# A GRU between two feed-forward layers: the loop over tiles written out, and the state's parts written into the tile buffers without copies on GpSimd

## The diff under test

The loop over tiles, and the loop over pieces of the weights, are written out, so that every semaphore value and address is a constant; the extra semaphore increments that stood between waits (`wait_apart`) are gone. `hx`, `hT_steps` and `hT_tile` become two tile buffers `hT[0]`, `hT[1]` of the form of `hT_tile`. VectorE writes the high and low parts of step s straight into columns 16s to 16s+15 of the buffer of its tile. The next step's products read those columns, and the last layer's products read the whole buffer. VectorE waits, at the first step of a tile, until the base product of the tile two before is done.

```diff
-            for c in range(-3, 2):
-                all_slots(c)
-            with engine.Fori(2, TILES - 5) as c:
-                all_slots(c)
-            for c in range(TILES - 5, TILES + 1):
-                all_slots(c)
+            for c in range(-3, TILES + 1):
+                for s in range(STEPS):
+                    slot(c, s)
...
-            with engine.Fori(SUM_PARTS // 2, TURNS // 2) as turn:
-                piece(turn, 0)
-                piece(turn, 1)
+            for p in range(SUM_PARTS, PIECES // 2):
+                piece(p // 2, p % 2)
...
-        hx = sb("hx", [P, KD, 2, B], F16)
-        hT_steps, hT_tile = sb("hT_steps", [P, 2 * KD, STEPS, B], F16), sb("hT_tile", [P, 2 * KD, P], F16)
+        hx_first = sb("hx_first", [P, 2 * KD, B], F16)
+        hT = [sb(f"hT{u}", [P, 2 * KD, P], F16) for u in range(2)]
...
+        def hx(t):
+
+
+            if t < 0:
+                return hx_first[:, :, :]
+            c, s = t // STEPS, t % STEPS
+            return hT[c % 2][:, :, s * B:(s + 1) * B]
+
+        def h_part(t, u):
+            return hx(t)[:, u::2, :]
...
-                wait(dve, hcopy, c * STEPS + s)
-
+                if s == 0:
+                    wait(dve, base_mm, c - 1)
...
-                v.scalar_tensor_tensor(hx[:, :, 0, :], by_chunk(zh[:, :]), 0.5, by_chunk(zn[:, :]), ALU.mult,
+                v.scalar_tensor_tensor(h_part(t1 - 1, 0), by_chunk(zh[:, :]), 0.5, by_chunk(zn[:, :]), ALU.mult,
                                        ALU.subtract).then_inc(hx_hi, 1)
...
-                if R:
-                    pool.wait_ge(hx_ok, c * STEPS + (s + 2))
-                    if s == 0:
-                        wait(pool, htile, count(c, 1))
-                    wait_apart(pool, passed)
-                    g.tensor_copy(hT_steps[:, :, s, :], hx[:, :, :, :].rearrange("p k u b -> p (k u) b"))\
-                        .then_inc(hcopy, 1)
-                if R and s == STEPS - 1:
-                    pool.wait_ge(hcopy, c * STEPS + STEPS)
-                    if L:
-                        pool.wait_ge(base_mm, count(l, 1, 1))
-                    wait_apart(pool, passed)
-                    g.tensor_copy(hT_tile[:, :, :], hT_steps[:, :, :, :].rearrange("p k s b -> p k (s b)"))\
-                        .then_inc(htile, 1)
...
-                    last = mm(out, hT_tile[:, 2 * k + x, :], wl_parts[:, k, begin:begin + n], start=k + w + x == 0,
+                    last = mm(out, hT[l % 2][:, 2 * k + x, :], wl_parts[:, k, begin:begin + n], start=k + w + x == 0,
...
-                    pe.wait_ge(htile, count(l, 1, 1))
+                    pe.wait_ge(hx_ok, (l + 1) * STEPS + 1)
...
-                                      hx[:, k, :, :].rearrange("p u b -> p (u b)"), start=k + u == 0,
+                                      hx(t)[:, 2 * k:2 * k + 2, :], start=k + u == 0,
```

More of the change, by code:

```diff
@@ L64, in count @@
 def count(tile, per_tile, more=0):
[L66 to L70, removed]
+    if tile < 0:
+        return 0
+    if tile >= TILES:
+        return TILES * per_tile
     return tile * per_tile + more
 def wait(engine, sem, value):
-    if not (isinstance(value, int) and value <= 0):
+    if value > 0:
         engine.wait_ge(sem, value)
-def wait_apart(engine, passed):
-    engine.sem_inc(passed, 1)
 def blocked(ap):
@@ L253, in build @@
                              "z_less_one_times_n_ready", "h_ready", "h_high_part", "h_parts_ready"))
-        hcopy, htile = sem("hT_step_copied"), sem("hT_tile_ready")
         x1in_loaded, x1b_done = sem("x1_in_loaded"), sem("x1_bias_ready")
@@ L261, in build, with over_tiles @@
                              "wxa_turned", "wxaT_ready"))
-        passed = sem("passed")
         base_mm, y_mm, y_ok, y_stored = sem("base_mm"), sem("y_mm"), sem("y_ready"), sem("y_stored")
         block = ctx.enter_context(nc.Block())
-        def over_tiles(engine, slot):
-            def all_slots(c):
+        def over_tiles(slot):
+            for c in range(-3, TILES + 1):
                 for s in range(STEPS):
                     slot(c, s)
-            for c in range(-3, 2):
-                all_slots(c)
-            with engine.Fori(2, TILES - 5) as c:
-                all_slots(c)
-            for c in range(TILES - 5, TILES + 1):
-                all_slots(c)
         TURNS = PIECES // 2
@@ L284, in count_piece, with over_pieces @@
             return turn * 2 + (u + more)
-        def over_pieces(engine, piece, sums, attention, slot, ahead=0):
+        def over_pieces(piece, sums, attention, slot, ahead=0):
             for p in range(SUM_PARTS):
@@ L310, in gi_gate @@
         def gi_gate(c, gate):
[L312 to L316, removed]
-            return part.rearrange("p (k n) -> p k n", k=KD)
+            at = (c % 2 * 3 + gate) * D
+            part = gi[:, at:at + D]
+            return part.rearrange("p (k n) -> p k n", k=KD)
+        def hx(t):
[5 more added lines that the diff above has]
+            return hx(t)[:, u::2, :]
         def nothing(step):
@@ L322, in stages @@
         def stages(c):
-            if not isinstance(c, int):
-                return True, True, True, True, True, True
             return tuple(0 <= c + d < TILES for d in (4, 3, 2, 1, 0, -1))
@@ L334, in piece @@
                 wait(sp, w_y, count_piece(turn, u, -1))
-                wait_apart(sp, passed)
                 at = (turn * 2 + u) * P
-                src = ffn_w[at:at + P, :] if isinstance(turn, int) else ffn_w[bass.ds(at, P), :]
-                sp.dma_start(wst[u][:, :], src).then_inc(w_loaded[u], 16)
+                sp.dma_start(wst[u][:, :], ffn_w[at:at + P, :]).then_inc(w_loaded[u], 16)
             def loads(c):
@@ L365, in stores @@
                     sp.wait_ge(y_ok, count(c - 1, 1, 1))
-                    wait_apart(sp, passed)
                     sp.dma_start(rows(out, c - 1), y[:, :]).then_inc(y_stored, 16)
             def rows(dram, t):
-                if isinstance(t, int):
-                    return dram[t * P:(t + 1) * P, :]
-                return dram[bass.ds(t * P, P), :]
+                return dram[t * P:(t + 1) * P, :]
             def slot(c, s):
@@ L376, in slot @@
                     loads(c)
-                    if isinstance(c, int) and c == -4:
+                    if c == -4:
                         load_x_in(0)
-                if s == 4 and (not isinstance(c, int) or c + 5 < TILES):
+                if s == 4 and c + 5 < TILES:
                     load_x_in(c + 5)
-                if isinstance(c, int) and c == -4:
+                if c == -4:
                     if s == 3:
@@ L386, in slot @@
                         sp.dma_start(wih[:, s - 3, :], W_hh[:, s - 3, :]).then_inc(whh_loaded, 16)
-                if isinstance(c, int) and c == -3 and s == STEPS - 2:
+                if c == -3 and s == STEPS - 2:
                     sp.dma_start(wl[:, 1:KD + 1, :], WL).then_inc(wl_loaded, 16)
@@ L394, in slot @@
                     stores(c)
-            over_pieces(sp, piece, nothing, nothing, slot)
-            over_tiles(sp, slot)
+            over_pieces(piece, nothing, nothing, slot)
+            over_tiles(slot)
             sp.wait_ge(y_stored, 16 * TILES)
@@ L433, in piece @@
                 act.wait_ge(w_mm, count_piece(turn, u, 1))
-                nc.scalar.activation(wq[:, bass.ds(turn * 2 + u, 1), :], ps[:, :].bitcast(BF16).unsqueeze(1),
+                nc.scalar.activation(wq[:, turn * 2 + u:turn * 2 + u + 1, :], ps[:, :].bitcast(BF16).unsqueeze(1),
                                      ACT.Copy).then_inc(w_ev, 1)
@@ L529, in others @@
                     act.wait_ge(gi_mm, count(i, 3, g + 1))
-                    if isinstance(c, int) and c == -1:
+                    if c == -1:
                         act.wait_ge(c_dve, 4)
@@ L546, in slot @@
                     nc.scalar.activation(n[:, :], n_pre[:, :], ACT.Tanh, scale=HALF_S_INV).then_inc(n_ok, 1)
-                if isinstance(c, int) and c in (-3, -2, 0):
+                if c in (-3, -2, 0):
                     weights(c, s)
                 others(c, s, Q, F, E, I, L)
-            over_pieces(act, piece, load_x, attention, slot, ahead=1)
-            over_tiles(act, slot)
+            over_pieces(piece, load_x, attention, slot, ahead=1)
+            over_tiles(slot)
         @block.vector
@@ L573, in piece @@
             def piece(turn, u):
-                if not (isinstance(turn, int) and turn == TURNS - 1 and u == 1):
+                if not (turn == TURNS - 1 and u == 1):
                     scales(turn + u, 1 - u)
@@ L709, in gru_weights @@
                     v.tensor_scalar(b_h[:, :], b_h[:, :], S_WH, None, ALU.mult).then_inc(c_dve, 1)
-                    v.tensor_scalar(hx[:, :, 0, :], by_chunk(h[:, :]), S_H, None, ALU.mult).then_inc(hx_hi, 1)
+                    v.tensor_scalar(h_part(-1, 0), by_chunk(h[:, :]), S_H, None, ALU.mult).then_inc(hx_hi, 1)
                     dve.wait_ge(hx_hi, 1)
```

(53 more changed lines are left out.)

## The program it belongs to

```
# layer 0: x (16, 256, 512), rows of 512
attended = softmax over 8 block sums of x ...          # one row, then Wo: proj
u  = layernorm(x_steps + proj) * gamma + beta
x1 = x + mx_linear(silu(mx_linear(u, w_gate)) * mx_linear(u, w_up), w_down)

# layer 1: GRU over 256 time steps, batch 16, D 512
def cell(h, x):
    gi = x @ W_ih + b_ih ; gh = h @ W_hh + b_hh
    r = sigmoid(i_r + h_r) ; z = sigmoid(i_z + h_z)
    n = tanh(i_n + r * h_n)
    return (1 - z) * n + z * h
hs = scan(cell, cond, x1)

# its last layer, on hs: router (top 2 of 16), base and low-rank products
h = silu(hs @ rw1.T + rb1) ; logits = h @ rw2.T + rb2 + gates
out = x1 + hs @ W.T + bias + sum over experts (hs @ A.T) * coeff @ B
```

## The kernel as it stood

| | |
|---|---|
| median of 3 runs | 1940.21 us |
| profiled execution | 1945.7 us, span 1943.9 us |
| TensorE matmul busy | 1646.0 us (85%) |
| VectorE busy | 1597.8 us (82%) |
| ScalarE busy | 664.4 us (34%) |
| GpSimd busy | 654.8 us (34%) |
| mean granted TensorE clock | 0.934 |
| 1000 to 1200 us: PE, DVE, POOL busy | 188.32, 166.65, 68.95 us |

### One profiled run, no edit

The page is one execution under the profiler, slowest core; times in us unless marked ns, Lnnn a source line. Parts: engine busy times, 40 slices in busy tenths (PEclk is TensorE's granted clock), DMA queues, the critical chain, the costliest instruction groups (busy, mean ns, idle before and its releaser), DMA issues. The chain is left out here.

```text
span 1943.9 us, 81883 instructions
## 1 busy us (share of the span) xinstructions
PE 1646.0 (85%) x32972; PEld 1247.0 (64%) x32972; DVE 1597.8 (82%) x5651; ACT 664.4 (34%) x1712; POOL 654.8 (34%) x859
## 2 busy tenths in 40 slices
PE   5422348999999999999999999999999999999976
PEld 2211116777777777777777777777777777778864
DVE  8999987888888888888788888888888888887653
ACT  1111224433333333333333333333333333333331
POOL 4555323333333333333323333333333333332111
PEclk8755569999999999999999999999999999999997
DMA  7413120000000000001000000000000000001000
GB/s 254 147 60 125 51 87 24 25 30 31 30 30 30 30 30 27 12 30 30 30 30 30 30 30 25 30 30 30 30 30 30 30 30 17 22 26 32 27 14 18
DMA packets 35405, 80.45 MB, mean 41 GB/s; under 512 B 4864, under 2 KB 5248, under 8 KB 34688
## 3 DMA queue, kind: packets, MB, share of 16 engines
q1 hardware_dynamic: 28080, 63.09, 9.6%
q10 hardware_dynamic: 6992, 12.13, 1.7%
HBM read 58.43 MB, written 16.78 MB: 39 GB/s over the span
## 5 line engine op out<-in xcount | busy, mean ns | idle before, releaser
L1299 PE MATMUL ps_rn<-hx,whh 128*128 128x32 f16 x16384 | 451.1, 176 | 77.1 <-DVE hx L725 47.5
L1299 PEld LDWEIGHTS ps_rn<-hx,whh 128*128 128x128 f16 x16384 | 430.8, 96 | 124.9 <-DVE hx L725 93.7
L1016 POOL COPY hT_steps<-hx 128x128 f16<-128x128 f16 x256 | 120.0, 469 | 978.7 <-DVE hx L725 978.7
L1192 PE MATMUL ps_gi<-x1T,wih 128*128 128x128 f16 x4608 | 288.6, 219 | 1.2 <-ACT gi L533 1.2
L1192 PEld LDWEIGHTS ps_gi<-x1T,wih 128*128 128x128 f16 x4608 | 270.3, 98 | 25.7 <-issue 1.7
L542 ACT ACTIVATE r_tanh<-r_pre,scale_half 128x64 f32<-128x64 f32 x256 | 89.0, 348 | 563.3 <-DVE r_pre L745 563.3
L1299 PE MATMUL ps_z<-hx,whh 128*128 128x32 f16 x8192 | 244.0, 176 | 0.0
L1299 PEld LDWEIGHTS ps_z<-hx,whh 128*128 128x128 f16 x8192 | 223.4, 96 | 0.0
L533 ACT ACTIVATE gi<-ps_gi,b_i,scale_x 128x128 f32 (+1 forms) x384 | 144.7, 457 | 166.2 <-PE ps_gi L1192 166.2
L1003 POOL TENSOR_TENSOR qf<-f8c,fe 128x512 bf16<-128x512 bf16 x128 | 135.8, 1061 | 119.3 <-DVE f8c L806 102.7
L1125 PE MATMUL ps_gate_up<-wq,qxT 128*128 128x512 bf16 x512 | 144.2, 398 | 32.3 <-issue 19.8
(11 more groups left out here) (197 smaller groups left out, 2765.5 us busy)
## 6 DMA issues: line engine op xcount, KB each, us to landing
wih<-in_x_steps ACTq DMA_DIRECT2D x32, 256.0 KB, 5.4
xin<-in_x_steps SPq DMA_DIRECT2D x32, 256.0 KB, 4.1
xres<-in_x_steps SPq DMA_DIRECT2D x32, 256.0 KB, 4.1
x_dram<-x SPq DMA_DIRECT2D x32, 256.0 KB, 2.8
x_in<-x_dram SPq DMA_DIRECT2D x32, 256.0 KB, 2.8
out_rows<-y SPq DMA_DIRECT2D x32, 256.0 KB, 2.0
wst<-in_ffn_w SPq DMA_DIRECT2D x12, 512.0 KB, 3.2
sg_gs<-in_ffn_w SPq DMA_DIRECT2D x12, 512.0 KB, 3.5
```

What stands on the lines that cost most here:

```text
L1016: g.tensor_copy(hT_steps[:, :, s, :], hx[:, :, :, :].rearrange("p k u b -> p (k u) b"))\
L1192: last = mm(ps_gi[:, j * P:(j + 1) * P], wih_parts[:, k, at:at + P], x1T[:, x, k, :], start=k + w + x == 0, stop=k == KD - 1 and w == 1)
L1299: last = mm(ps[:, (at + j) * 2 * B:(at + j + 1) * 2 * B], whh[:, k, u, gate * D + j * P:gate * D + (j + 1) * P], hx[:, k, :, :].rearrange( ...
```

## Measured

Run time went down by 5.1%.

The changed kernel takes 1841.89 us (median of 4 runs, 1841.39 to 1843.8), the one before 1939.33 us beside it: a ratio of 0.9489, 95% interval 0.9452 to 0.9525. It is 5% faster.

What follows compares the result with a forecast made beforehand. The prediction took TensorE to bound the kernel once the recurrence runs. From 1940 us it took 72 for the tile loop, 6 for the copies and 2 for the end and weight loop: 1860 us, 8 times in 10 between 1844 and 1882.

Steps and rivals of the forecast that it cites:

- The loop, forecast at 72 us: Tiles 2 to 26: writing out 25 looped tiles takes each from 51.34 to 48.46 us, 72 us less in all.
- The copies, forecast at 6 us for 32 tiles: GpSimd's copies in each tile: removing them gives an estimated net gain of 0.2 us a tile, 6 us over 32 tiles.
- one loss and one gain: Loss: gamma and beta inside step 2's chain can hold VectorE (n_pre 0.86 us, mean 0.30). Gain: last layer's coefficients come earlier.
- The end, forecast at 1 us: End of the kernel: the route product no longer waits for the last tile copy, 1.04 us.
- The loop over weight pieces, forecast at perhaps 1 us: Loop over pieces of the weights: writing it out gives perhaps 1 us.
- The way to a slower kernel: GpSimd meets n_pre in each of 256 steps, 0.56 us each: 143 us more, about 2010 us; slower by over 1%: 0.02.

## Review

### Why the prediction was right in direction and too small in size

The main cause of the time saved is that the 25 tiles of the hardware loop are written out. With both loops written out and everything else kept, copies too, the kernel took 1867.68 us against 1944.79 us beside it, 77 of some 100 us. The rest, 23 us by the ratios and 26 us by the medians, came with the removal of the copies. The forecast of 1860 us was 18 us too high: it had 6 us for that removal and 1 us for the end of the kernel, and 72 us for the loop over tiles.

**The loop, forecast at 72 us: right, 77 measured.** The forecast compared 25 looped tiles (51.34 us each) with a written tile of the same trace (48.46 us). Written out alone, the tiles took 48.24 us. What is paid for is mainly the return to the start of the loop: in the kernel before, the 24 tiles with a return took 51.44 us on average and the last one, which has none, 48.94 us. That is 2.5 us a return, some 60 of the 77 us. With two tiles in a turn the kernel took 1907.03 us, a return again cost 2.5 us, and TensorE waited on "issue" at the returns alone, 1.30 and 0.78 us in one turn. The other 0.4 to 0.7 us of a looped tile is there without a return too; that points at the values in registers, which no run takes alone. The two instruction queues together moved 5.23 MB before, 5.41 MB with 12 turns and 4.92 MB with everything written out. So the looped kernel, whose program holds 25 of the tiles only once, fetched its instructions again in each turn; the bytes do not grow with the number of returns. The Trainium skill, "Runtime: NRT & Kernel Launch", section "Instruction fetch mechanics", says that prefetch is sequential and a taken branch to a far target stalls until the target is fetched; the bytes and the waits agree, though no run shows the fetch itself ending a wait.

**The copies, forecast at 6 us for 32 tiles: the step that failed, as the term was mis-sized.** The prediction took 0.2 us a tile of net gain from GpSimd's new timing. Removing the copies gave 23 to 26 us. The tile period fell from 48.24 us written out with copies to 47.57 us without, 0.67 us a tile, which is 17 us of the 27 between the two profiled spans. Some 9 us more lie from tile 27 on, mostly in the step of wxa, the product of the last layer's low-rank part with its coefficients: in tiles 29, 30 and 31 it went from 7.55, 7.77 and 7.55 us to 5.27, 5.08 and 5.94; the granted clock of the first two rose there as well, from 0.96 and 0.92 to 1.00. The forecast had named one loss and one gain. GpSimd's two operations that apply gamma and beta of the norm do start inside step 2's chain now, and cost there: step 2 went from 5.01 to 5.69 us. The coefficients do come earlier: step 6 fell from 6.35 to 5.65 us. What it had not named is that gamma and beta, in leaving step 3, free VectorE's rn and n_pre there: step 3 fell from 6.51 to 5.90 us.

**Why the copies cost, though they were off the path.** It took the wait for the state and the copy's own time together. With GpSimd waiting for each step and copying nothing the kernel took 1839.88 us; with copies that wait for nothing, 1841.65 us; with both, 1860.82 us. With the waits and just two small copies a tile, behind steps 2 and 5, it took 1858.21 us. The wait puts GpSimd's work right behind the state. By itself it already held n_pre, VectorE's sum ahead of the tanh, at 0.95 us in place of 0.23 in step 3, and wxa at 1477 ns on average against 958; but it also kept gamma and beta out of step 2, which is why it cost nothing in all. A copy behind the wait pushed that work later still. Behind step 2 it had the beta operation meet rn, VectorE's product that goes into that sum: rn took 0.64 us in place of 0.21, and step 3 went from 6.07 us with the waits alone to 6.51. Behind step 5 it made the coefficients late, 20.3 us of waits in all against 13.4, and step 6 went from 5.92 to 6.27 us. The Trainium skill, "SBUF — State Buffer", section "SBUF: two separate sides", says that VectorE and GpSimd share a pair of ports by an exclusive lock, taken by a VectorE operation in a two-port mode, or by one with two inputs in SBUF against a GpSimd one that reads SBUF. The traces agree for two inputs: rn (0.64 us) and n_pre (0.97 us) have two such inputs and end with the GpSimd operation beside them, while r_half, which reads PSUM, took 0.23 us under the same gamma operation. The clip (1.31 us) and fe (0.87 us) have one input and were held too; no run shows in which mode they ran.

**The end, forecast at 1 us: right in kind.** In the last tile of the written-out kernel with copies, the route product starts at 1847.62 us, 1.74 us after the state's last operation starts at 1845.88. In the kernel with waits and copies of a constant, which reads the buffers directly, it is 0.28 us (1839.78 after 1839.50), as it is in the changed kernel (1820.97 after 1820.69). That is 1.5 us. The loop over weight pieces, forecast at perhaps 1 us, gave about 0.5 us.

**The way to a slower kernel, n_pre held in every step, about 2010 us: did not happen.** GpSimd, no longer in step with the state, did not meet n_pre in every step: in the changed kernel it is held in none of those on the trace, and its mean went down from 296 to 225 ns.

Left open: the kernel with waits and copies of a constant stays some 6 us below the one that copies the state itself (0.0033 x 1940). 1.5 us of it is the end, and about 3 us the tile period, 48.11 against 48.24 us; whether the buffers or the copies' exact times make that difference, no run separates.

### What to carry to other kernels

Where a trace holds both the looped and the written form of a stage, the difference of their periods is the price of the loop; here 3.1 us a looped tile, of which 2.5 us go with each return, so fewer and longer turns buy most of it. Compare too the last pass of the loop, which no return follows: it separates the return from the rest. Idle time on a helper engine does not make its work free: look for the operations of the critical engine whose mean lies above their minimum, and at what the helper ran then. Size that term step by step, each step of a tile against its neighbour, since a gain in one step and a loss in another need not cancel.

### What the runs showed that was not expected

A wait and a copy, each free alone (1839.88 and 1841.65 us), cost 19 to 21 us together, and two copies of some 0.4 and 0.6 us a tile cost nearly as much as nine. The kernel with GpSimd still waiting for each step has the shortest tile of all, 47.35 us against 47.57 us: gamma and beta then stay out of step 2, which saves 0.72 us there, and steps 3 and 6 lose 0.17 and 0.27 us; by the intervals of the ratios its time is not told apart from the changed kernel's.
